# Recommendation tower with an interaction network: GpSimd pre-adds half of two rounds for the row sums, and three operations of the loop change places

## The chip, the cores and the metric

One core of one Trainium2 chip. The metric is the device time of one execution in microseconds (us), the median of several runs.

## The reference

For 512 rows, 40 embedding tables are gathered (32 numbers from each), and two layers of a compressed interaction network run on them; a small network of three matrix products ends it. Cut to what matters:

```python
e = stack([tbl_f[ids[:, f]] for f in range(40)], axis=1)      # 512 x 40 x 32
res = e
for wq, wk, wv, cw in layers:                                 # two layers, 200 outputs each
    phi = einsum('bfk,bgk->bkfg', e * wk, res * wq)           # g: 40, then 200
    alpha = softmax(phi, axis=2)                              # over the 40 f
    x = alpha * transpose(e * wv, (0, 2, 1))[:, :, :, None]
    out = einsum('bkc,cj->bjk', x.reshape(B, 32, -1), cw[0])
    outs.append(out); res = out
z = concatenate(outs, axis=1).sum(axis=-1)
h = relu(concatenate([z, dense_ctx], axis=1) @ W_top1 + b_top1)
y = relu(h @ W_top2 + b_top2) @ W_top3
```

The softmax is over f, so for every row b, k and g there is an exp of 40 numbers, their sum, its reciprocal, and a product.

## The kernel before

All arithmetic is in float32. Work goes in quads: four rows of the batch, 128 quads in all, 4 x 32 (b, k) pairs on the 128 partitions. The program is written by hand, engine by engine, with semaphores between the engines; each engine has a function `turn(t, u, ...)`, and the order of the calls in it is the order of the work. u is the parity of the turn and names one of two buffers. In turn t an engine works on several quads at once: the first layer runs three or four quads ahead, the second layer's products of quad t are made, and quads t-1 and t-2 are finished. `run_turns` calls the turns from -5 on; quads 2 to 123 are in hardware loops of two turns each on all engines but GpSimd. In the turns 2 to 21, 34 to 53 and 66 to 85 the next 128 rows are gathered too (GpSimd's `fetch_some`, ScalarE's `major_some`), 60 turns in all. From turn 34 on each turn also contracts one block of an earlier chunk ("step").

The second layer of a quad, by its names and lines:

- `phi_of` (L873): TensorE makes phi in five rounds r of 8 of the 40 f each, into the four banks of pF. All five rounds use the same banks, so a round's product waits for the exp of the round before.
- `exp_1` (L685): ScalarE takes the exp of a round from pF into `ex`, 128 x 1600.
- `sums_of` (L854): TensorE adds the exps over f by products with the selection matrix `sel`, per round two halves h of the 400 columns and four rows b, 8 products, collected in pS. In the profile every float32 product shows as two records, so a round's sum is 16. Rounds 2, 3, the pair and round 4 are summed, round 4 in the next turn, behind the transposes.
- `add_pair` (L408): GpSimd adds the exps of rounds 0 and 1 into `pair` beforehand, so that TensorE sums the two as one. It waits for round 1's exp.
- `rec_1` (L524), `spread_rec` (L909), `norm` (L539): VectorE takes the reciprocal of the sums, TensorE spreads it over the partitions, VectorE multiplies the exps of the four rows b by it, two from TensorE's spread and two from copies (`copy_rec`, ScalarE, L699). `xsum_of` (L921, L926): TensorE's weighted sums, which `keep_xsum` (ScalarE, L714) copies out.

The first layer of a quad is one tile `x0` of 1600 columns: `make_abc` (L385, L386) and `make_phi0` (GpSimd, L423) make the outer product, `shift0` (VectorE, L593) subtracts a bound that `low` and `guard0` (L579, L586) form, `exp_0` (ScalarE, L725) takes the exp in place, `sum_0` and `rec_0` (VectorE, L510, L517) give the reciprocal of its sums, `scale_x0` (GpSimd, L413, L416) multiplies twice, `turn_x0` (TensorE, L825) transposes into the banks of pF, `keep_x0T` (ScalarE) copies from there, `out0_of` (TensorE, L898) is the product with the layer's weights. `keep_out0` (ScalarE, L691) copies its result, which `z0_of` (TensorE, L815) sums at the start of the next turn. The transposes use the same banks as phi: they stand between the last exp of one turn and round 0's product of the next.

In GpSimd's turn the order is: `make_abc`, `make_phi0`, `make_as`, `make_vsel`, the gathers, `add_pair`, `scale_x0`, and at the end of the loop `load_early` (loads of weights for the last block). In ScalarE's turn round 0's exp comes first, then `exp_0` and `keep_xsum`, then the other rounds with copies between them, and `keep_out0` last. SP's queue does the round trips through memory, among them `load_er` (L256), which waits until `make_abc` is done with the tile.

Of the kernel before, what the change touches and what calls it, by code (L numbers as in the profile page):

```python
# [5 lines left out]
ALU = mybir.AluOpType  # L6
# [74 lines left out]
def cin_tower(nc, ids, tables, dense, wa, wq1, wd, cw0, cw1, w1, b1, w2, b2, w3, consts, x_scratch, out):  # L81
    with ExitStack() as ctx:
# [9 lines left out]
        def dram(name, shape):  # L92
# [89 lines left out]
            ekf_kept e2_kept rows_stored e_turned e_kept er_loaded ea_loaded abc_made as_made amax_made w_made  # L182
            vsel_made phi0_made guard_step phi0_shifted exp0_made sum0_made rec0_made x0_scaled x0_made
            x0_turned x0T_kept out0_made out0_kept z0_made z0_kept c_made c_stored u_loaded xphi_made
            phi_made exp_made pair_made sums_made rec_made rec_spread rec_stored rec_copied mult_made x_summed xsum_kept spilled
            step_loaded step_turned step_kept step_made z1_added early_loaded last_rows dense_moved
            last_turned last_act last_dve last_made last_kept z1_turned z1_kept
            dense_turned dense_kept h1_made h1_kept h1_kept_dve h2_made h2_kept h2_kept_dve y_made y_kept y_stored"""
# [180 lines left out]
        def _(pool):  # L369
# [34 lines left out]
            def add_pair(t, u):  # L404
# [2 lines left out]
                    pool.wait_ge(s["sums_made"], t)  # L407
                pool.tensor_tensor(pair[:], ex[:, u, :, 0, :], ex[:, u, :, 1, :], ALU.add).then_inc(s["pair_made"], 1)  # L408

            def scale_x0(t, u):  # L410
                v = x0[:, u, :].rearrange("p (g f) -> p g f", f=F)
                pool.wait_ge(s["rec0_made"], t + 1)
                pool.tensor_tensor(v, v, rec0[:].unsqueeze(2).to_broadcast([P, F, F]),  # L413
                                   ALU.mult).then_inc(s["x0_scaled"], 1)
                pool.wait_ge(s["x0_scaled"], t + 1)
                pool.tensor_tensor(v, v, abc[:, u, 2, :].unsqueeze(1).to_broadcast([P, F, F]),  # L416
                                   ALU.mult).then_inc(s["x0_made"], 1)
# [19 lines left out]
            def turn(t, u, fetched, chunk):  # L437
                if live(t + 4):
                    make_abc(t + 4, u)
                    make_phi0(t + 4, u)  # L440
                if live(t + 2):
                    make_as(t + 2, u)
                if live(t):
                    make_vsel(t, u)
                if fetched is not None:
                    fetch_some(t, u, *fetched)
                if live(t):
                    add_pair(t, u)
                if live(t + 3):
                    scale_x0(t + 3, 1 - u)  # L450
                if isinstance(t, int) and 124 <= t < QUADS:
                    load_early(t)

# [27 lines left out]
        def _(dve):  # L481
# [31 lines left out]
            def rec_0(t):  # L513
                dve.wait_ge(s["sum0_made"], t + 1)
                if counts(t):
                    dve.wait_ge(s["x0_scaled"], t)
                dve.reciprocal(rec0[:], sum0[:]).then_inc(s["rec0_made"], 1)  # L517
# [78 lines left out]
            def turn(t, u, fetched, chunk):  # L596
                step = chunk is not None and step_of(t)
                if live(t - 1):
                    rec_1(t - 1)
                if step:  # L600
                    add_z1(t, chunk)
                if live(t - 1):
                    norm(t - 1, 1 - u, 0)
                    norm(t - 1, 1 - u, 1)
                if live(t + 3):
                    sum_0(t + 3, 1 - u)
                    rec_0(t + 3)
                if live(t + 4):
                    ends0(t + 4, u)
                if live(t + 1):  # L610
                    max_a(t + 1, 1 - u)
                    make_w(t + 1, 1 - u)
                filling = isinstance(t, int) and t < 0
                if live(t + 2) and not filling:
                    make_c(t + 2)
                if live(t - 1):
                    norm(t - 1, 1 - u, 2)
                    norm(t - 1, 1 - u, 3)
                if live(t + 4):
                    low(t + 4, u)  # L620
                    guard0(t + 4, u)
                    shift0(t + 4, u)
                if live(t + 2) and filling:
                    make_c(t + 2)
# [20 lines left out]
        def _(act):  # L645
# [88 lines left out]
            def turn(t, u, fetched, chunk):  # L734
                step = chunk is not None and step_of(t)
                filling = isinstance(t, int) and t < 0
                if filling and live(t + 3):
                    exp_0(t + 3, 1 - u)
                if live(t + 1):
                    keep_z0(t + 1)  # L740
                if live(t + 2):
                    keep_x0T(t + 2, step)
                if step:
                    keep_step(t)
                for r in range(Q):
                    if live(t):
                        exp_1(t, u, r)
                    if r == 0 and live(t + 3) and not filling:
                        exp_0(t + 3, 1 - u)
                    if r == 0 and live(t - 2):  # L750
                        keep_xsum(t - 2)
                        if isinstance(t, int) and t >= QUADS:
                            move_rows(t - 2)
                    if r in (2, 3) and live(t - 1) and not last_quad(t - 1):
                        copy_rec(t - 1, r - 2)
                    if r == 2 and live(t + 1):
                        split_c(t + 1, 1 - u)
                if live(t + 2):
                    keep_out0(t + 2)
                if fetched is not None:  # L760
                    major_some(u, *fetched)

# [37 lines left out]
        def _(pe):  # L800
# [39 lines left out]

            def sums_of(t, u, r):

                if r == 1:
                    pe.wait_ge(s["pair_made"], t + 1)
                else:
                    pe.wait_ge(s["exp_made"], t * 5 + r + 1)
                if r == 2 and counts(t):
                    pe.wait_ge(s["rec_made"], t)
                if r == 2 and counts(t - 1):
                    pe.wait_ge(s["xsum_kept"], t - 1)  # L850
                for h in range(KH):
                    for b in range(NB):
                        src = pair[:, b, h * G:(h + 1) * G] if r == 1 else ex[:, u, b, r, h * G:(h + 1) * G]
                        ins = pe.matmul(pS[K * b:K * b + K, :], sel[:, h, :], src,  # L854
                                        start=(r == 2 and h == 0), stop=(r == Q - 1 and h == KH - 1),
                                        skip_group_check=True)
                if r == Q - 1:
                    ins.then_inc(s["sums_made"], 1)

            def phi_of(t, u, r, step=False):  # L860
                if r == 0:
# [85 lines left out]
            def turn(t, u, fetched, chunk):  # L947
                step = chunk is not None and step_of(t)
                if live(t + 1):
                    z0_of(t + 1)  # L950
                if live(t + 2):
                    turn_x0(t + 2, u)
                if step:
                    turn_step(t)
                if live(t - 2):
                    xsum_of(t - 2, u, 3)
                if live(t - 1):
                    sums_of(t - 1, 1 - u, Q - 1)
                if live(t):
                    phi_of(t, u, 0, step)  # L960
                if step:
                    contract(t)
                if live(t - 1):
                    spread_rec(t - 1, 0)
                if live(t):
                    phi_of(t, u, 1)
                if live(t + 2):
                    out0_of(t + 2, 0, step)
                if live(t):
                    phi_of(t, u, 2)  # L970
                if live(t + 2):
                    out0_of(t + 2, 1, step)
                if live(t):
                    phi_of(t, u, 3)
                    sums_of(t, u, 2)
                if live(t - 1):
                    xsum_of(t - 1, 1 - u, 0)
                    xsum_of(t - 1, 1 - u, 1)
                if live(t):
                    phi_of(t, u, 4)  # L980
                    sums_of(t, u, 3)
                    sums_of(t, u, 1)
                if live(t - 1):
                    xsum_of(t - 1, 1 - u, 2)

            def drain(t, u):

                turn_step(t)
                xsum_of(t - 2, u, 3)
                sums_of(t - 1, 1 - u, Q - 1)  # L990
                contract(t)
                spread_rec(t - 1, 0)
                clear_x()
                top1_z0((0, 1))
                spread_rec(t - 1, 1)
                xsum_of(t - 1, 1 - u, 0)
                xsum_of(t - 1, 1 - u, 1)
                turn_step(t + 1)
                contract(t + 1)
                xsum_of(t - 1, 1 - u, 2)  # L1000
                top1_z0((2,))
                xsum_of(t - 1, 1 - u, 3)
# [141 lines left out]
```

## Time and profile before

| | |
|---|---|
| median of 3 runs | 2738.14 us (2738.03 to 2741.23) |
| the profiled execution | 2739.15 us |
| its span | 2737.3 us |
| granted clock of TensorE, mean | 0.986 |
| busy: TensorE (PE) | 2573.4 us, 94% |
| TensorE's weight loads (PEld, beside PE) | 2053.0 us, 75% |
| VectorE (DVE) | 2189.8 us, 80% |
| GpSimd (POOL) | 2041.7 us, 75% |
| ScalarE (ACT) | 1678.2 us, 61% |

The profile is of one execution. Busy shares are averages over the span; a wait of an engine is told by what ended it. TensorE's records overlap, since its products are pipelined: the time that a group takes from the engine is read from the chain in order of time, where each piece runs to the start of the next. SPq and the like are the engines' DMA issue.

### The profile page before, as it was taken

To read this page: it belongs to the slowest core of one execution; us is meant where nothing else is said; L and a number is where in the kernel's file an instruction comes from. 1 tells how busy PE (TensorE), PEld (TensorE's weight loads), DVE (VectorE), ACT (ScalarE), POOL (GpSimd) and SP (SyncE) were. 2 spreads that over 40 slices of the span, in tenths; PEclk is the share of its full clock that TensorE was granted. 3 is DMA by queue.
4 is the path that set the end of the run, shared out by engine and by line. 5 is a ranking of instruction groups with operands and counts; after the bars stand their busy time and mean duration, and the time that the engine had idled before them with its cause. 6 is when DMAs were issued, how large, how long until landed. Compare 5 with 4: busy or idle time off the path is not lost.

```text
span 2737.3 us, 103244 instructions
## 1 busy us (share of the span) xinstructions
PE 2573.4 (94%) x42248; PEld 2053.0 (75%) x42248; DVE 2189.8 (80%) x2178; ACT 1678.2 (61%) x2240; POOL 2041.7 (75%) x1220
## 2 busy tenths in 40 slices
PE   0659999999999999999999999999999999999989
PEld 0547777777777878878888888778788888888866
DVE  1458888878888888888888888878888888888852
ACT  1436666666666666666666666666666666666641
POOL 6757888867778888877778888877777777777730
PEclk9889999999999999999999999999999999999989
DMA  3142222222222222232222222223222222222243
GB/s 94 29 129 53 58 54 58 54 72 55 57 63 72 73 70 76 69 87 73 70 72 73 72 73 72 68 63 96 69 73 69 74 66 75 66 76 66 76 119 93
DMA packets 204747, 196.78 MB, mean 72 GB/s; under 512 B 52746, under 2 KB 201706, under 8 KB 204667
## 3 DMA queue, kind: packets, MB, share of 16 engines
q1 hardware_dynamic: 197114, 186.38, 25.3%
q0 software_dynamic: 7168, 9.03, 1.8%
q8 instruction: 55, 0.90, 0.1%
q10 hardware_dynamic: 384, 0.26, 0.1%
q14 instruction: 26, 0.21, 0.0%
HBM read 141.22 MB, written 61.77 MB: 74 GB/s over the span
## 4 chain that ended last, share of the span: by engine, by line
PE 89%; POOL 3%; DVE 2%; DMA 2%; issue 1%; SPq 1%; ACT 1%; ACTq 0%; DVEq 0%; POOLq 0%
PE pO L898 21%; PE pF L873 19%; PE pSX L854 13%; PE pSX L921 13%; PE pF L825 7%; PE pR L909 4%; PE pSX L926 3%; PE pO L886 3%; PE pO L815 2%; DVE rec L524 2%; POOL ex L371 1%; PE pF L838 1%; PE pO L1061 1%; POOL x L416 1%; POOL x L413 1%
## 5 line engine op out<-in xcount | busy, mean ns | idle before, releaser
L685 ACT ACTIVATE ex<-pF 128x1600 f32<-128x1600 f32 x640 | 965.4, 1508 | 704.5 <-PE pF L873 704.5
L539 DVE TENSOR_TENSOR ex<-ex,pR 128x2000 f32<-128x2000 f32 x512 | 1121.5, 2231 | 115.1 <-PE pR L909 86.5
L408 POOL TENSOR_TENSOR pair<-ex 128x1600 f32<-128x1600 f32 x128 | 459.9, 3593 | 306.9 <-ACT ex L685 306.9
L873 PE MATMUL pF<-xphi,wphi 32*128 32x200 f32 x10240 | 617.3, 355 | 36.3 <-ACT ex L685 35.3
L898 PE MATMUL pO<-cw_sb,x0T 124*128 124x200 f32 (+1 forms) x3328 | 635.0, 342 | 1.3 <-ACT x0T L672 1.3
L898 PEld LDWEIGHTS pO<-cw_sb,x0T 124*128 124x128 f32 (+1 forms) x3328 | 556.6, 191 | 62.4 <-issue 60.3
L873 PEld LDWEIGHTS pF<-xphi,wphi 32*128 32x128 f32 x10240 | 418.9, 185 | 176.2 <-issue 102.0
L423 POOL TENSOR_TENSOR x<-abc 128x1600 f32<-128x1600 f32 x128 | 368.6, 2880 | 173.9 <-PE pF L825 173.8
L416 POOL TENSOR_TENSOR x<-x,abc 128x1600 f32<-128x1600 f32 x128 | 464.2, 3626 | 10.0
L921 PE MATMUL pSX<-ex,vsel 128*32 128x200 f32 x8192 | 447.7, 337 | 0.0
L524 DVE RECIPROCAL rec<-pSX 128x200 f32<-128x200 f32 x128 | 180.2, 1408 | 244.8 <-PE pSX L854 244.8
L413 POOL TENSOR_TENSOR x<-x,rec 128x1600 f32<-128x1600 f32 x128 | 369.0, 2883 | 9.4 <-DVE rec L517 2.4
L854 PE MATMUL pSX<-ex,sel 128*32 128x200 f32 x6144 | 339.7, 339 | 0.0
L921 PEld LDWEIGHTS pSX<-ex,vsel 128*32 128x32 f32 x8192 | 243.6, 111 | 81.0 <-issue 7.7
L593 DVE TENSOR_TENSOR x<-x,pR 128x1600 f32<-128x1600 f32 x128 | 233.0, 1821 | 13.5 <-POOL x L423 9.0
L510 DVE TENSOR_REDUCE sum<-x 128x40 f32<-128x1600 f32 x128 | 231.9, 1812 | 14.7 <-ACT x L725 14.7
L825 PE MATMUL pF<-cst,x 128*124 128x128 f32 (+1 forms) x1664 | 212.6, 280 | 25.6 <-POOL x L416 25.6
L854 PEld LDWEIGHTS pSX<-ex,sel 128*32 128x32 f32 x6144 | 163.4, 110 | 93.0 <-issue 61.9
L668 ACT COPY x0T<-pF 124x512 f32<-124x512 f32 x384 | 201.1, 594 | 43.4 <-PE pF L825 43.3
L563 DVE SCALAR_TENSOR_TENSOR wphi<-a_s,a_max,pR 128x640 f32<-128x640 f32 x256 | 214.1, 878 | 16.4 <-DVE a_max L553 0.2
L926 PEld LDWEIGHTS pSX<-ex,vsel 128*32 128x32 f32 x8192 | 179.7, 111 | 41.5
L825 PEld LDWEIGHTS pF<-cst,x 128*124 128x124 f32 (+1 forms) x1664 | 190.3, 145 | 26.2 <-issue 21.5
(102 smaller groups left out, 2346.6 us busy)
## 6 DMA issues: line engine op xcount, KB each, us to landing
rec_bc<-r_rows SPq DMA_DIRECT2D x254, 200.0 KB
c_rows<-c SPq DMA_DIRECT2D x256, 100.0 KB
u<-c_rows SPq DMA_DIRECT2D x128, 200.0 KB, 2.4
cwq<-cw_b SPq DMA_DIRECT2D x96, 195.3 KB
x_scratch<-xsum SPq DMA_DIRECT2D x126, 125.0 KB, 3.5
xq<-x_scratch SPq DMA_DIRECT2D x96, 125.0 KB
r_rows<-rec SPq DMA_DIRECT2D x127, 50.0 KB, 1.9
e_rows<-ekf SPq DMA_DIRECT2D x8, 640.0 KB, 3.9
```

Source lines behind the costliest of these rows:

```text
L408: pool.tensor_tensor(pair[:], ex[:, u, :, 0, :], ex[:, u, :, 1, :], ALU.add).then_inc(s["pair_made"], 1)
L413: pool.tensor_tensor(v, v, rec0[:].unsqueeze(2).to_broadcast([P, F, F]), ALU.mult).then_inc(s["x0_scaled"], 1)
L416: pool.tensor_tensor(v, v, abc[:, u, 2, :].unsqueeze(1).to_broadcast([P, F, F]), ALU.mult).then_inc(s["x0_made"], 1)
L423: pool.tensor_tensor(x0[:, u, :].rearrange("p (g f) -> p g f", f=F), abc[:, u, 1, :].unsqueeze(2).to_broadcast([P, F, F]), abc[:, u, 0, :] ...
L539: dve.tensor_tensor(ex[:, u, b, :, :], ex[:, u, b, :, :], pR[:, b % 2, 0:KH * G].unsqueeze(1).to_broadcast([P, Q, KH * G]), ALU.mult).then ...
L685: nc.scalar.activation(ex[:, u, :, r, :], pF[:, :, 0:KH * G], ACT.Exp).then_inc(s["exp_made"], 1)
L825: ins = pe.transpose(pF[0:n, ch // 4, (ch % 4) * P:(ch % 4 + 1) * P], x0[:, u, ch * ROWS0:ch * ROWS0 + n], ident)
L854: ins = pe.matmul(pS[K * b:K * b + K, :], sel[:, h, :], src, start=(r == 2 and h == 0), stop=(r == Q - 1 and h == KH - 1), skip_group_chec ...
L873: ins = pe.matmul(pF[:, b, h * G:(h + 1) * G], wphi[K * b:K * b + K, u, n:n + P], xphi[K * b:K * b + K, u, h * G:(h + 1) * G], start=True, ...
L898: ins = pe.matmul(pO[:, 0:G], x0T[0:n, ch, :], cw0_sb[0:n, ch, :], start=(ch == 0), stop=(ch == NCH - 1))
L921: pe.matmul(pX[K * c:K * c + K, 0:G], w[:, h * Q + c, :], ex[:, u, b, c, h * G:(h + 1) * G], start=False, stop=False, skip_group_check=True)
L926: ins = pe.matmul(pX[K * c:K * c + K, G:G + part], w[:, h * Q + Q - 1, :], ex[:, u, b, Q - 1, g0:g0 + part], start=False, stop=(b == NB - ...
```

## The change

`add_half`, new on GpSimd behind `scale_x0`, adds the first halves (200 of the 400 columns of each row b) of rounds 2 and 3 into the first halves of `pair`, once TensorE has read the pair sum (semaphore `pair_read`). TensorE's `sums_of` leaves out the first half of rounds 2 and 3, and a new `half_of`, behind round 4's sum in the next turn, sums what GpSimd added (semaphore `half_made`). On ScalarE `exp_0` goes ahead of round 0's exp and `keep_out0` ahead of round 4's. On VectorE `sum_0` and `rec_0` go between the first and the second product. The flags `start` and `stop` of the sums follow the new order.

```diff
@@ gpsimd
+            def add_half(t, u):
+
+                pool.wait_ge(s["exp_made"], t * 5 + 4)
+                pool.wait_ge(s["pair_read"], t + 1)
+                pool.tensor_tensor(pair[:, :, 0:G], ex[:, u, :, 2, 0:G], ex[:, u, :, 3, 0:G], ALU.add
+                                   ).then_inc(s["half_made"], 1)
...
                 if live(t + 3):
                     scale_x0(t + 3, 1 - u)
+                if live(t):
+                    add_half(t, u)
@@ vector
                 if live(t - 1):
                     norm(t - 1, 1 - u, 0)
-                    norm(t - 1, 1 - u, 1)
                 if live(t + 3):
                     sum_0(t + 3, 1 - u)
                     rec_0(t + 3)
+                if live(t - 1):
+                    norm(t - 1, 1 - u, 1)
@@ scalar
+                if live(t + 3) and not filling:
+                    exp_0(t + 3, 1 - u)
                 for r in range(Q):
+                    if r == Q - 1 and live(t + 2):
+                        keep_out0(t + 2)
                     if live(t):
                         exp_1(t, u, r)
-                    if r == 0 and live(t + 3) and not filling:
-                        exp_0(t + 3, 1 - u)
...
-                if live(t + 2):
-                    keep_out0(t + 2)
@@ tensor
-                for h in range(KH):
+                for h in range(1 if r in (2, 3) else 0, KH):
                     for b in range(NB):
                         src = pair[:, b, h * G:(h + 1) * G] if r == 1 else ex[:, u, b, r, h * G:(h + 1) * G]
                         ins = pe.matmul(pS[K * b:K * b + K, :], sel[:, h, :], src,
-                                        start=(r == 2 and h == 0), stop=(r == Q - 1 and h == KH - 1),
-                                        skip_group_check=True)
-                if r == Q - 1:
-                    ins.then_inc(s["sums_made"], 1)
+                                        start=(r == 2), stop=False, skip_group_check=True)
+                if r == 1:
+                    ins.then_inc(s["pair_read"], 1)
+
+            def half_of(t):
+                pe.wait_ge(s["half_made"], t + 1)
+                for b in range(NB):
+                    ins = pe.matmul(pS[K * b:K * b + K, :], sel[:, 0, :], pair[:, b, 0:G], start=False, stop=True,
+                                    skip_group_check=True)
+                ins.then_inc(s["sums_made"], 1)
...
                     sums_of(t - 1, 1 - u, Q - 1)
+                    half_of(t - 1)
```

Three places show how the instructions stand. Lines of the changed program differ from those of the profile by 7 to 17. First TensorE, in the loop over turns 2 to 21, from the last weighted sum to round 0's product, before and with the change:

```order
L846 ISA
L854 MATMUL pSX<-ex,sel 32x200 [waits exp_made]
L854 MATMUL pSX<-ex,sel 32x200 x7
L862 REGISTER_ALU
L863 ISA [waits xphi_made]
L873 MATMUL pF<-xphi,wphi 128x200 [waits x0T_kept,w_made]
```

```order
L857 ISA
L865 MATMUL pSX<-ex,sel 32x200 [waits exp_made]
L865 MATMUL pSX<-ex,sel 32x200 x7
L873 MATMUL pSX<-pair,sel 32x200 [waits half_made]
L873 MATMUL pSX<-pair,sel 32x200 x3
L879 REGISTER_ALU
L880 ISA [waits xphi_made]
L890 MATMUL pF<-xphi,wphi 128x200 [waits x0T_kept,w_made]
```

Four products on `pair`, with a wait of their own, stand between round 4's sum and round 0's product. Second ScalarE, in the same loop, from the end of `keep_x0T` (`x0T<-pF`) to round 1's exp (`ex<-pF`); `x<-x` is `exp_0`:

```order
L672 COPY x0T<-pF 112x128 [waits x0_turned]
L682 REGISTER_ALU
L685 ACTIVATE ex<-pF 128x4x400 [waits x_summed,phi_made]
L724 REGISTER_ALU
L725 ACTIVATE x<-x 128x1600 [waits phi0_shifted]
L714 COPY xsum<-pSX 128x250 [waits spilled,rec_made,x_summed]
L682 REGISTER_ALU
L685 ACTIVATE ex<-pF 128x4x400 [waits phi_made]
```

```order
L682 COPY x0T<-pF 112x128 [waits x0_turned]
L734 REGISTER_ALU
L735 ACTIVATE x<-x 128x1600 [waits phi0_shifted]
L692 REGISTER_ALU
L695 ACTIVATE ex<-pF 128x4x400 [waits x_summed,phi_made]
L724 COPY xsum<-pSX 128x250 [waits spilled,rec_made,x_summed]
L692 REGISTER_ALU
L695 ACTIVATE ex<-pF 128x4x400 [waits phi_made]
```

The first layer's exp and its wait for the shift now stand ahead of round 0's exp. Third GpSimd, a turn that gathers (`stage<-tbl_dram`), from `make_vsel` to the next outer product:

```order
L401 TENSOR_TENSOR vsel<-e_f,wm 128x4x80 [waits x_summed]
L371 DMA stage<-tbl_dram,idx 128x32 x2
L408 TENSOR_TENSOR pair<-ex 128x1600 [waits sums_made,exp_made]
L413 TENSOR_TENSOR x<-x,rec 128x1600 [waits rec0_made]
L416 TENSOR_TENSOR x<-x,abc 128x1600 [waits x0_scaled]
L385 TENSOR_TENSOR abc<-er,w_row 128x40 [waits x0_made,er_loaded]
L386 TENSOR_TENSOR abc<-er,w_row 128x80
L423 TENSOR_TENSOR x<-abc 128x1600 [waits abc_made,x0_turned]
```

```order
L401 TENSOR_TENSOR vsel<-e_f,wm 128x4x80 [waits x_summed]
L371 DMA stage<-tbl_dram,idx 128x32 x2
L408 TENSOR_TENSOR pair<-ex 128x1600 [waits sums_made,exp_made]
L420 TENSOR_TENSOR x<-x,rec 128x1600 [waits rec0_made]
L423 TENSOR_TENSOR x<-x,abc 128x1600 [waits x0_scaled]
L414 TENSOR_TENSOR pair<-ex 128x4x200 [waits pair_read,exp_made]
L385 TENSOR_TENSOR abc<-er,w_row 128x40 [waits x0_made,er_loaded]
L386 TENSOR_TENSOR abc<-er,w_row 128x80
L430 TENSOR_TENSOR x<-abc 128x1600 [waits abc_made,x0_turned]
```

One addition of half the size stands between the second multiplication of `x0` and `make_abc`.

## Rows read from the trace of the kernel before

**Rows 1.** The page's chain of work that ended last, shares by engine.

```profile
PE 89%; POOL 3%; DVE 2%; DMA 2%; issue 1%; SPq 1%; ACT 1%; ACTq 0%; DVEq 0%; POOLq 0%
```

**Rows 2.** Timeline, 1303 to 1326 us: start, duration in us, engine, line; idle time, releaser.

```profile
1303.13 4.38 DVE L539 TENSOR_TENSOR ex<-ex,pR 128x2000 f32<-128x2000 f32 x2 [0.52 <-PE pR L909]
...
1306.07 3.59 POOL L408 TENSOR_TENSOR pair<-ex 128x1600 f32<-128x1600 f32 x1 [3.42 <-ACT ex L685]
...
1307.43 1.81 DVE L510 TENSOR_REDUCE sum<-x 128x40 f32<-128x1600 f32 x1
...
1309.28 0.40 DVE L517 RECIPROCAL rec<-sum 128x40 f32<-128x40 f32 x1
...
1309.76 2.88 POOL L413 TENSOR_TENSOR x<-x,rec 128x1600 f32<-128x1600 f32 x1
...
1312.72 3.62 POOL L416 TENSOR_TENSOR x<-x,abc 128x1600 f32<-128x1600 f32 x1
...
1313.96 1.51 ACT L685 ACTIVATE ex<-pF 128x1600 f32<-128x1600 f32 x1 [1.51 <-PE pF L873]
...
1315.37 0.32 ACT L691 COPY out<-pO 128x200 f32<-128x200 f32 x1
...
1316.17 0.52 PE L815 MATMUL pO<-cst,out 128*100 128x4 f32 x4
1316.26 0.26 DVE L579 TENSOR_SCALAR pR<-abc,ends 128x40 f32<-128x40 f32 x1
...
1316.55 1.61 PE L825 MATMUL pF<-cst,x 128*124 128x128 f32 x13
...
1316.65 0.36 POOL L386 TENSOR_TENSOR abc<-er,w_row 128x80 f32<-128x80 f32 x1
...
1316.85 1.82 DVE L593 TENSOR_TENSOR x<-x,pR 128x1600 f32<-128x1600 f32 x1
...
1319.19 0.86 PE L854 MATMUL pSX<-ex,sel 128*32 128x200 f32 x16
...
1319.98 0.96 PE L873 MATMUL pF<-xphi,wphi 32*128 32x200 f32 x16
...
1321.08 1.50 ACT L685 ACTIVATE ex<-pF 128x1600 f32<-128x1600 f32 x1 [1.86 <-PE pF L873]
...
1322.48 1.53 ACT L725 ACTIVATE x<-x 128x1600 f32<-128x1600 f32 x1
...
1322.64 0.96 PE L873 MATMUL pF<-xphi,wphi 32*128 32x200 f32 x16
...
1324.16 1.52 ACT L685 ACTIVATE ex<-pF 128x1600 f32<-128x1600 f32 x1
1325.22 0.59 SPq L256 DMA_DIRECT2D er<-e_rows  x1
1325.75 3.60 POOL L408 TENSOR_TENSOR pair<-ex 128x1600 f32<-128x1600 f32 x1 [3.50 <-ACT ex L685]
```

**Rows 3.** Timeline of turn 127, ScalarE: rounds 0 and 1, without the first layer.

```profile
2644.43 1.50 ACT L685 ACTIVATE ex<-pF 128x1600 f32<-128x1600 f32 x1 [2.21 <-PE pF L873]
...
2647.02 1.50 ACT L685 ACTIVATE ex<-pF 128x1600 f32<-128x1600 f32 x1 [0.82 <-PE pF L873]
```

**Rows 4.** The chain in order of time, near 1319 us: start, us, what.

```profile
1319.37 0.68 PE pSX L854 x16
```

**Rows 5.** Groups of GpSimd by line: busy us, mean ns of one.

```profile
L393 POOL TENSOR_TENSOR a_s<-ea,ws 128x80 f32<-128x80 f32 x128 | 45.5, 356 | 0.0
```

**Rows 6.** Timeline of GpSimd in turns that fetch, 868 to 888 us.

```profile
868.13 3.59 POOL L408 TENSOR_TENSOR pair<-ex 128x1600 f32<-128x1600 f32 x1 [1.16 <-ACT ex L685]
...
880.31 2.88 POOL L423 TENSOR_TENSOR x<-abc 128x1600 f32<-128x1600 f32 x1 [1.15 <-PE pF L825]
...
887.82 3.59 POOL L408 TENSOR_TENSOR pair<-ex 128x1600 f32<-128x1600 f32 x1 [1.23 <-ACT ex L685]
```

**Rows 7.** Timeline at the end of the loop, TensorE.

```profile
2662.45 0.79 PE L838 MATMUL pF<-cst,xq 128*125 128x128 f32 x2 [2.95 <-DMA cwq<-cw_b]
```

More of the change, by code:

```diff
@@ L184, in cin_tower @@
             x0_turned x0T_kept out0_made out0_kept z0_made z0_kept c_made c_stored u_loaded xphi_made
-            phi_made exp_made pair_made sums_made rec_made rec_spread rec_stored rec_copied mult_made x_summed xsum_kept spilled
+            phi_made exp_made pair_made pair_read half_made sums_made rec_made rec_spread rec_stored rec_copied mult_made x_summed xsum_kept spilled
             step_loaded step_turned step_kept step_made z1_added early_loaded last_rows dense_moved
@@ L990, in drain @@
                 sums_of(t - 1, 1 - u, Q - 1)
+                half_of(t - 1)
                 contract(t)
```

## The prediction

> **What bounds the kernel now.** I read the chain of waits first. TensorE holds 89% of it [rows 1]: look for a stage of any other engine with a share, there is none. That says where the time lies, not what a change is worth, so the timeline of one turn of the loop came next. Follow one loop through it [rows 2]: GpSimd starts the pair sum at 1306.07, as soon as round 1's exp is there; multiplies the first layer's tile twice; ends at 1312.72 + 3.62 = 1316.34. TensorE starts the transposes of that tile at 1316.55, goes on to round 0's product at 1319.98; ScalarE takes its exp at 1321.08; round 1's product starts at 1322.64, its exp at 1324.16; GpSimd starts the next pair sum at 1325.75. That is 10.27 + 0.21 + 3.43 + 1.10 + 1.56 + 1.52 + 1.59 = 19.68 us, the whole turn. So TensorE's own row of work and this loop through GpSimd and ScalarE are equally long: a gain on one shows only if the other shrinks too. From here on "turn" is this turn, and the steps below are put on both.
>
> The forecast is made against the profiled execution, 2739.15 us with a span of 2737.3; the median of the runs shown is 2738.14, so 1 us lower. About 0.2%, 5.5 us, is what a measurement can tell from no change.
>
> **TensorE's products.** The 16 records of one round's sum take 0.68 us of the chain [rows 4]; in the timeline they show 0.86, which is overlap with what follows. Rounds 2 and 3 lose half of theirs, 2 x 0.34 = 0.68 us less per turn. The added product reads GpSimd's half: 8 records, 0.34 us more. For TensorE alone that is 0.34 us per turn. But the places differ. What goes lies between round 3's product and the transposes, where the GpSimd part of the loop runs beside it; what comes lies between the transposes and round 0's product, in the loop itself. So the loop becomes 0.34 us longer, not shorter, by this edit alone.
>
> **ScalarE's order.** Now round 0's exp (1321.08) is followed by the first layer's (1322.48, 1.53 us) and only then, at 1324.16, by round 1's, although its product began at 1322.64 [rows 2]. Where no first layer is left to do, round 1's exp starts 2647.02 - 2644.43 = 2.59 us after round 0's, with the copy of the sums still between them [rows 3]; in the full turn it is 3.08. The move takes 0.49 us out of the loop. It costs nothing if the first layer's exp fits ahead of round 0's: ScalarE waits there 1.86 us for TensorE [rows 2], which will be about 0.34 more with the added product ahead; the exp takes 1.53. It needs the shifted tile, which VectorE ends at 1316.85 + 1.82 = 1318.67 [rows 2], before ScalarE's wait begins at 1319.22. If that cover goes, each 0.1 us by which VectorE is late puts round 0's exp back.
>
> **VectorE's order.** The two products end at 1307.5, the sum is done at 1309.24, its reciprocal at 1309.68; GpSimd starts its multiplication at 1309.76 [rows 2]. With a pair sum that starts 0.5 us earlier, GpSimd would stand waiting for it; one product of 4.38 / 2 = 2.19 us is put behind, which makes the reciprocal 2.2 us earlier. The sum needs the first layer's exp, which is done before round 0's by the step above. The second product now ends at 1307.5 + 1.81 + 0.40 = 1309.7; its readers, TensorE's second weighted sum and ScalarE's second copy of the reciprocals, stand behind round 3's product and exp, so after 1310. The work behind it on VectorE is not moved. Cost: none; without this move most of ScalarE's 0.49 us would be lost.
>
> **out0's copy.** TensorE reads it at 1316.17; the copy runs 1315.37 to 1315.69 behind the last exp [rows 2]. With TensorE 0.68 us earlier it would be wanted at 1315.49. Ahead of the last exp ScalarE waits 1.51 us [rows 2], so 0.32 us of copy is hidden there. Cost nothing, and it avoids 0.2 us.
>
> **GpSimd's half.** The trace has no sum of 800 elements. The nearest rows are the pair sum, 1600 elements in 3.59 us [rows 2], and a product of 80 in 0.356 [rows 5]: those are the bounds, and the straight line between them, 2.13 ns an element, gives 0.356 + 720 x 0.00213 = 1.89 us, which I take since both are two-input operations. The Trainium skill (GPSIMD Engine Reference, Engine selection) would have such an addition on VectorE, GpSimd being about twice as slow; the trace agrees on the ratio, 3.59 against 1.82 us for 1600 elements [rows 2]. By that rule the addition is a loss of 0.9 us where both engines have work, and the sum below would be gone; by the idle time of rows 6 it is hidden, and the sum stays.
>
> The half stands behind the two multiplications and ahead of the next tile's abc. What it waits for, round 3's exp and TensorE's read of the pair sum, stands in TensorE's order ahead of out0's product at 1316.17 and is over when GpSimd is free at 1316.34; its own reader comes behind the last round's sum, 1319.19 + 0.68 = 1319.87, while it ends near 1318.3 [rows 2]. Behind it are queued abc, the outer product of the tile after next, a_s, vsel, and in 60 turns two gathers, then the next pair sum. SP's load of er waits for abc, now at 1316.65, some 2 us later then; SP issues it at 1325.22 [rows 2], so 6 us remain. In a turn with gathers GpSimd idles 1.15 + 1.23 us of 19.69 [rows 6], so it is occupied for 17.31; with 1.89 and a gap of 0.10 that is 19.30. It fits, with little to spare.
>
> **The sum.** The loop: - 0.49 (exp), + 0.34 (added product) = - 0.15 us. In the full turn the transposes start 0.21 us after GpSimd is done [rows 2]; TensorE will be there 0.68 us sooner and GpSimd 0.5, so TensorE now waits for GpSimd alone, and some 0.04 us of that 0.21 should go: - 0.19 us per turn. For 125 turns that is 24 us; the last three have no first layer and follow TensorE, 3 x 0.34 = 1 us. Together - 25: 2739.15 - 25 = 2714 for the profiled execution, **2713 us** as a median. The end of the loop is open by 3 us either way: TensorE waits 2.95 us there for step loads [rows 7], and the half stands ahead of GpSimd's early weight loads in the last turns, so that they collide with other transfers than now.
>
> **The rivals.**
> - GpSimd becomes the bound in the turns with gathers. Its occupied 17.31 us plus the half reaches the forecast turn of 19.49 at a half of 2.08 us, and today's turn at 2.27. At 2.27 only the other 65 turns gain: 65 x 0.19 = 12, 2726 us. Its bound of 3.59 would make 60 turns 1.3 us longer, 2738 + 79 - 12 = 2805. For it: four separate pieces of 200 in the operand. Against: the pair sum has four as well. 0.13.
> - TensorE alone decides: if GpSimd's part follows more closely than I think, 128 x 0.34 = 43 us, 2695. Against: x0's second multiplication ends only 0.21 us before the transposes start. 0.06.
> - Round 1's exp does not come earlier, because the copy of the sums right ahead of it waits for VectorE's reciprocal. Then the added 0.34 us stays in the loop: 125 x 0.34 = + 42, 2780. Against: the turn without a first layer has that order, and 2.59 us [rows 3]. 0.05.
> - It ends slower through VectorE. Its small operation at 1316.26 and the shift behind it (1316.85) now run beside the half; today GpSimd is then in short operations or idle. If GpSimd's addition held up that small operation until it ends, near 1318.3 - 0.5 = 1317.8, the shift would end 1.55 us later, at 1320.2; the first layer's exp, now at the head of ScalarE's row, would end at 1321.8, where round 0's exp is due at 1320.9. It decides from 0.65 us of delay on; at 1.55 the turn is 0.9 - 0.19 = 0.7 us longer, + 89 us, 2827. Against: today the small operation starts while GpSimd's second multiplication still runs, and takes 0.26 us all the same. The Trainium skill (SBUF — State Buffer, Who interferes with whom) tells of such a lock between the two engines: who comes first holds the shared port for its whole instruction. By its conditions, two inputs in SBUF or a two-port mode, a VectorE operation with its output in PSUM should be free; the 0.26 us agrees, but no row has this pair side by side for long. 0.06.
> - The edits cancel and nothing measurable is left, 2738: the 0.15 us of the loop is small against what a new wait on TensorE may cost. 0.06.
>
> **How the numbers follow.** Forecast 0.64, with its own range from 0.10 us a turn and a bad end (2728) to 0.23 and a good end (2705). All five rivals together 0.36. Faster: 0.64 + 0.06 + 0.10 of the first rival's 0.13 = 0.80. Same: 0.06 + 0.03 = 0.09. Slower: 0.05 + 0.06 = 0.11. Range for 8 in 10: 2703 to 2729, the forecast's own and most of the first rival's.
>
> **What would show it.** Right: round 1's exp 2.6 us after round 0's; the pair sum 4.2 us after it instead of 4.67; TensorE waiting about 0.1 us for GpSimd ahead of the transposes; a turn of about 19.45 to 19.5; the half near 1.9 us; idle time of GpSimd ahead of the pair sum in gather turns nearly gone, but not TensorE waiting for it. Wrong: idle time of ScalarE ahead of the first layer's exp that ends with VectorE's shift and runs past TensorE's product; TensorE waiting for the half; a pair sum that starts behind the gathers and not with round 1's exp.

## The result and the profile after

The changed kernel takes 2695.72 us (median of 4 runs, 2691.32 to 2697.8) against 2738.09 for the kernel before: a ratio of 0.984, 95% interval 0.982 to 0.986, that is 42 us less. The forecast was 25 us less. The profiled execution took 2697.37 us with a span of 2695.6.

The chain of work that ended last, shares by engine, on the changed kernel's page; it answers to [rows 1]:

```profile
PE 86%; POOL 3%; DMA 3%; DVE 2%; issue 2%; SPq 1%; ACT 1%; DVEq 0%; ACTq 0%; POOLq 0%
```

TensorE again, and again the line does not say what a change is worth. Two groups of GpSimd and ScalarE on the same page (busy us, mean ns of one, idle time before):

```profile
L695 ACT ACTIVATE ex<-pF 128x1600 f32<-128x1600 f32 x640 | 963.8, 1506 | 623.1 <-PE pF L890 623.0
...
L414 POOL TENSOR_TENSOR pair<-ex 128x800 f32<-128x800 f32 x128 | 242.9, 1897 | 48.1 <-PE pSX L865 48.1
```

The half takes 1897 ns; the forecast said 1.89 us. Now the timeline of one turn of the changed kernel, start, duration, engine, line, idle time and releaser; it answers to [rows 2], with line numbers that are 7 to 17 higher (`add_half` L414, `scale_x0` L420 and L423, `rec_0` L526, the transposes L835, `half_of` L873, the exps of the rounds L695 and of the first layer L735):

```profile
1284.01 1.50 ACT L695 ACTIVATE ex<-pF 128x1600 f32<-128x1600 f32 x1 [0.48 <-PE pF L890]
...
1286.59 1.50 ACT L695 ACTIVATE ex<-pF 128x1600 f32<-128x1600 f32 x1 [0.82 <-PE pF L890]
...
1288.17 3.60 POOL L408 TENSOR_TENSOR pair<-ex 128x1600 f32<-128x1600 f32 x1 [2.70 <-ACT ex L695]
...
1289.74 0.40 DVE L526 RECIPROCAL rec<-sum 128x40 f32<-128x40 f32 x1
...
1291.73 2.88 POOL L420 TENSOR_TENSOR x<-x,rec 128x1600 f32<-128x1600 f32 x1
...
1294.69 3.63 POOL L423 TENSOR_TENSOR x<-x,abc 128x1600 f32<-128x1600 f32 x1
...
1298.28 1.89 POOL L414 TENSOR_TENSOR pair<-ex 128x800 f32<-128x800 f32 x1
...
1298.48 1.61 PE L835 MATMUL pF<-cst,x 128*124 128x128 f32 x13
...
1298.87 0.25 DVE L588 TENSOR_SCALAR pR<-abc,ends 128x40 f32<-128x40 f32 x1
...
1301.31 1.54 ACT L735 ACTIVATE x<-x 128x1600 f32<-128x1600 f32 x1 [0.16 <-DVE x L602]
...
1301.80 0.52 PE L873 MATMUL pSX<-pair,sel 128*32 128x200 f32 x8
...
1303.35 1.50 ACT L695 ACTIVATE ex<-pF 128x1600 f32<-128x1600 f32 x1 [0.50 <-PE pF L890]
```

Round 1's exp starts 1286.59 - 1284.01 = 2.58 us after round 0's (3.08 before), the pair sum 4.16 (4.67 before). The first layer's reciprocal is done at 1290.14, well before GpSimd wants it at 1291.73, and GpSimd goes from one operation to the next with 0.08 us between them at most. `scale_x0` ends at 1298.32, 14.31 us after round 0's exp; before it was 14.92 (table below). TensorE starts the transposes 0.16 us later, and no wait is noted there; the forecast had named a wait of about 0.1 us at this place. The whole turn is 1303.35 - 1284.01 = 19.34 us.

The chain in order of time (start, us, what) prices TensorE's two sums in this turn; it answers to [rows 4]:

```profile
1301.30 0.68 PE pSX L865 x16
1301.98 0.34 PE pSX L873 x8
```

Round 4's sum still has 16 records and 0.68 us; the half has 8 and 0.34. Each of rounds 2 and 3 now has 8 records where it had 16, so together 0.68 us less. GpSimd in a turn that gathers, answering to [rows 6]:

```profile
847.13 1.91 POOL L414 TENSOR_TENSOR pair<-ex 128x800 f32<-128x800 f32 x1
...
856.29 3.59 POOL L408 TENSOR_TENSOR pair<-ex 128x1600 f32<-128x1600 f32 x1 [0.30 <-ACT ex L695]
...
866.39 1.90 POOL L414 TENSOR_TENSOR pair<-ex 128x800 f32<-128x800 f32 x1
```

From half to half 19.26 us; GpSimd waits 0.30 of them ahead of the pair sum, and what ends that is ScalarE's exp, not the gathers. So it is occupied for 18.96.

For the comparison below, some numbers for each kernel, in us, taken from the traces: the mean distance between the starts of round 0's exps of neighbouring turns, by stage. "`x0` done" is the end of GpSimd's second multiplication and "transposes" the start of TensorE's first product of them, both counted from round 0's exp of the turn, means over the turns 88 to 123.

| kernel | turn, 4 to 20 (gathers) | turn, 22 to 32 | turn, 88 to 123 | `x0` done | transposes | transposes to next exp |
|---|---|---|---|---|---|---|
| before | 19.42 | 19.42 | 19.64 | 14.92 | 15.15 | 4.49 |
| changed | 19.09 | 19.09 | 19.30 | 14.30 | 14.47 | 4.83 |
| half alone | 19.64 | 19.65 | 19.89 | 14.91 | 15.04 | 4.85 |
| order alone | 19.42 | 19.42 | 19.64 | 14.31 | 15.15 | 4.49 |
| VectorE's order back | 19.64 | 19.64 | 19.90 | 14.92 | 15.04 | 4.85 |
| first layer's exp back | 19.57 | 19.57 | 19.79 | 14.80 | 14.93 | 4.85 |
| changed, `x0` cut | 19.09 | 19.09 | 19.30 | 10.95 | 14.47 | 4.83 |
| before, `x0` cut | 19.42 | 19.46 | 19.64 | 11.56 | 15.15 | 4.49 |

The turn went from 19.64 to 19.30, by 0.34 us, and by as much, within 0.01, in the two stages ahead of it in the table. From the first turn's round 0 exp to that of turn 127 it is 2536.19 us before (108.24 to 2644.43) and 2495.29 after (108.16 to 2603.45): 40.9 of the 41.8 us by which the span shrank. The rest is the end of the kernel, where TensorE's wait for step loads was 2.95 us [rows 7]. On the timeline of the changed kernel it is 0.54:

```profile
2618.37 0.48 PE L848 MATMUL pF<-cst,xq 128*125 128x128 f32 x2 [0.54 <-DMA cwq<-cw_b]
```

From round 0's exp of turn 127 to the end of the span it is 92.1 us, 92.9 before: most of the shorter wait is taken up by other transfers.

So the sign was as forecast, and each move did its part, but a turn gained 0.34 us instead of 0.19. That is what TensorE's own row gives up, the rival "TensorE alone decides" with its 2695 us. The experiments ask why the loop through GpSimd and ScalarE did not hold it back.

### The profile page after: what moved, and what is told of

It is laid out like the page before. It is cut to its first block, busy times and chain, and to the rows that moved or that the text cites. A ratio compares the mean times of both kernels' runs of the same rounds, so it can differ in the third digit from the quotient of the medians.

```text
span 2695.6 us, 101514 instructions
## 1 busy us (share of the span) xinstructions
PE 2527.3 (94%) x41224; PEld 2018.1 (75%) x41224; DVE 2189.4 (81%) x2178; ACT 1708.1 (63%) x2240; POOL 2268.5 (84%) x1348
## 4 chain that ended last, share of the span: by engine, by line
PE 86%; POOL 3%; DMA 3%; DVE 2%; issue 2%; SPq 1%; ACT 1%; DVEq 0%; ACTq 0%; POOLq 0%
PE pO L915 21%; PE pF L890 19%; PE pSX L938 13%; PE pSX L865 10%; PE pF L835 7%; PE pR L926 4%; PE pSX L943 3%; PE pO L903 3%; PE pO L825 2%; DVE rec L533 2%; PE pSX L873 2%; POOL ex L371 1%; PE pO L1080 1%; PE pF L848 1%; POOL x L423 1%
## 5 line engine op out<-in xcount | busy, mean ns | idle before, releaser
L695 ACT ACTIVATE ex<-pF 128x1600 f32<-128x1600 f32 x640 | 963.8, 1506 | 623.1 <-PE pF L890 623.0
L423 POOL TENSOR_TENSOR x<-x,abc 128x1600 f32<-128x1600 f32 x128 | 463.9, 3625 | 10.0
L420 POOL TENSOR_TENSOR x<-x,rec 128x1600 f32<-128x1600 f32 x128 | 368.9, 2882 | 2.4 <-DVE rec L526 2.4
L414 POOL TENSOR_TENSOR pair<-ex 128x800 f32<-128x800 f32 x128 | 242.9, 1897 | 48.1 <-PE pSX L865 48.1
L865 PE MATMUL pSX<-ex,sel 128*32 128x200 f32 x4096 | 251.2, 340 | 0.0
L835 PE MATMUL pF<-cst,x 128*124 128x128 f32 (+1 forms) x1664 | 211.7, 279 | 26.7 <-POOL x L423 26.6
L735 ACT ACTIVATE x<-x 128x1600 f32<-128x1600 f32 x128 | 197.1, 1540 | 33.4 <-DVE x L602 28.9
```

The source lines that it names most:

```text
L695: nc.scalar.activation(ex[:, u, :, r, :], pF[:, :, 0:KH * G], ACT.Exp).then_inc(s["exp_made"], 1)
L835: ins = pe.transpose(pF[0:n, ch // 4, (ch % 4) * P:(ch % 4 + 1) * P], x0[:, u, ch * ROWS0:ch * ROWS0 + n], ident)
L865: ins = pe.matmul(pS[K * b:K * b + K, :], sel[:, h, :], src, start=(r == 2), stop=False, skip_group_check=True)
```

## The experiments

The theory behind the forecast: two rows of work set the turn, TensorE's own and the loop through GpSimd and ScalarE, and both were equally long. Rival one: TensorE alone sets it, and the three moves are idle. Rival two: the loop alone sets it. "Half" stands for `add_half`, `half_of` and the shortened sums.

**Half alone.** The changed kernel with the three orders of before:

```diff
-                if live(t + 3) and not filling:
-                    exp_0(t + 3, 1 - u)
                 for r in range(Q):
-                    if r == Q - 1 and live(t + 2):
-                        keep_out0(t + 2)
                     if live(t):
                         exp_1(t, u, r)
+                    if r == 0 and live(t + 3) and not filling:
+                        exp_0(t + 3, 1 - u)
...
+                if live(t + 2):
+                    keep_out0(t + 2)
...
                     norm(t - 1, 1 - u, 0)
+                    norm(t - 1, 1 - u, 1)
                 if live(t + 3):
                     sum_0(t + 3, 1 - u)
                     rec_0(t + 3)
-                if live(t - 1):
-                    norm(t - 1, 1 - u, 1)
```

> GpSimd's half and TensorE's shorter sums alone; ScalarE, VectorE and the copy of out0 in the order of before. Two rows (TensorE's own work and the loop through GpSimd and ScalarE are equally long, a gain needs both): the added product stays in the loop, + 0.31 us for 125 turns, 2738 + 39 = 2777. Loop alone: the same. TensorE alone: 128 x 0.34 = 43 us less, 2695, as the whole change.

Measured: 2765.52 us, ratio 1.0114 (1.0092 to 1.0136): slower by 28 us. TensorE has 0.34 us less to do per turn and the kernel still loses. Its waits (engine, line, waited for; us in total, times, longest):

```profile
PE pF L834 <- POOL x L423: 76.2, 123, 19.8
```

and the place in one turn of its timeline:

```profile
1326.17 3.63 POOL L423 TENSOR_TENSOR x<-x,abc 128x1600 f32<-128x1600 f32 x1
...
1329.93 1.63 PE L834 MATMUL pF<-cst,x 128*124 128x128 f32 x13 [0.47 <-POOL x L423]
```

TensorE now stands 0.47 us ahead of the transposes until GpSimd's second multiplication ends, and this in every turn (123 times; the longest, 19.8, belongs to the fill). `x0` is done where it was, 14.91 us after round 0's exp. Behind the transposes the added product costs 0.36 (4.49 to 4.85 in the table), but the turn grows by 0.25 us only: TensorE, which now waits for `x0`, starts the transposes 0.13 us after it is done, where it took 0.23 before. So the loop had 0.1 us of room in the kernel before, and the two rows were not quite equally long. "TensorE alone", as a rule for both kernels, falls.

**Order alone.** The kernel before with the three moves, without the half:

```diff
+                if live(t + 3) and not filling:
+                    exp_0(t + 3, 1 - u)
                 for r in range(Q):
+                    if r == Q - 1 and live(t + 2):
+                        keep_out0(t + 2)
...
                     norm(t - 1, 1 - u, 0)
-                    norm(t - 1, 1 - u, 1)
                 if live(t + 3):
                     sum_0(t + 3, 1 - u)
                     rec_0(t + 3)
+                if live(t - 1):
+                    norm(t - 1, 1 - u, 1)
```

> The three moves on ScalarE and VectorE alone, without the half. Two rows: the loop gets some 0.6 us of slack, TensorE's row stays as it is and is full, 2735 to 2738. TensorE alone: the same. Loop alone (TensorE has slack enough): 0.5 us for 125 turns less, 2676.

Measured: 2737.26 us, ratio 0.9998 (0.9987 to 1.0009): no change, as the two rows have it. One turn:

```profile
1318.78 1.50 ACT L686 ACTIVATE ex<-pF 128x1600 f32<-128x1600 f32 x1 [0.42 <-PE pF L874]
...
1321.37 1.50 ACT L686 ACTIVATE ex<-pF 128x1600 f32<-128x1600 f32 x1 [0.82 <-PE pF L874]
...
1322.95 3.59 POOL L408 TENSOR_TENSOR pair<-ex 128x1600 f32<-128x1600 f32 x1 [2.99 <-ACT ex L686]
...
1329.46 3.63 POOL L416 TENSOR_TENSOR x<-x,abc 128x1600 f32<-128x1600 f32 x1
...
1333.93 1.61 PE L826 MATMUL pF<-cst,x 128*124 128x128 f32 x13
```

Round 1's exp 2.59 us and the pair sum 4.17 us after round 0's, as in the changed kernel; GpSimd is done at 1333.09, 0.84 before TensorE starts the transposes, with no wait. The loop has become shorter by 0.6 us, and nothing came of it, since TensorE's row is as long as ever: 19.64. "The loop alone" falls too.

**VectorE's order back**, and **first layer's exp back**: the changed kernel with one move undone each.

```diff
                     norm(t - 1, 1 - u, 0)
+                    norm(t - 1, 1 - u, 1)
                 if live(t + 3):
                     sum_0(t + 3, 1 - u)
                     rec_0(t + 3)
-                if live(t - 1):
-                    norm(t - 1, 1 - u, 1)
```

> The change with VectorE's order put back (first layer's sum behind the second product). Two rows: the reciprocal comes 8.3 us after round 0's exp, GpSimd's pair sum is done at 7.76, so it waits about 0.6 us, and the turn becomes 0.6 us longer: 2696 + 75 = 2771. TensorE alone: GpSimd has slack, 2696.

```diff
-                if live(t + 3) and not filling:
-                    exp_0(t + 3, 1 - u)
                 for r in range(Q):
...
                         exp_1(t, u, r)
+                    if r == 0 and live(t + 3) and not filling:
+                        exp_0(t + 3, 1 - u)
```

> The change with the first layer's exp behind round 0's again. Two rows: round 1's exp and the pair sum 0.5 us later, the transposes too, 2696 + 0.52 x 125 = 2761. TensorE alone: 2696.

Measured: 2762.21 us (1.0101, 1.0081 to 1.0121) and 2751.47 us (1.0051, 1.003 to 1.0071), so 66 and 56 us above the changed kernel: either undone move takes more than the whole gain. With VectorE's order back:

```profile
1315.99 3.60 POOL L408 TENSOR_TENSOR pair<-ex 128x1600 f32<-128x1600 f32 x1 [2.71 <-ACT ex L694]
...
1319.70 0.40 DVE L526 RECIPROCAL rec<-sum 128x40 f32<-128x40 f32 x1
...
1320.19 2.88 POOL L420 TENSOR_TENSOR x<-x,rec 128x1600 f32<-128x1600 f32 x1 [0.60 <-DVE rec L526]
...
1326.90 1.63 PE L834 MATMUL pF<-cst,x 128*124 128x128 f32 x13 [0.47 <-POOL x L423]
```

The pair sum comes early and ends at 1319.59, but the reciprocal starts only at 1319.70; GpSimd stands 0.60 us for it, and TensorE 0.47 ahead of the transposes. `x0` is done at 14.92, as in the kernel before: ScalarE's gain is lost to the last hundredth. The forecast said that without this move most of ScalarE's 0.49 us would be lost; so it was. With the first layer's exp back:

```profile
1309.38 1.50 ACT L695 ACTIVATE ex<-pF 128x1600 f32<-128x1600 f32 x1 [2.12 <-PE pF L890]
...
1312.46 1.52 ACT L695 ACTIVATE ex<-pF 128x1600 f32<-128x1600 f32 x1
...
1314.06 3.59 POOL L408 TENSOR_TENSOR pair<-ex 128x1600 f32<-128x1600 f32 x1 [3.20 <-ACT ex L695]
...
1315.12 0.40 DVE L526 RECIPROCAL rec<-sum 128x40 f32<-128x40 f32 x1
...
1317.61 2.88 POOL L420 TENSOR_TENSOR x<-x,rec 128x1600 f32<-128x1600 f32 x1
...
1320.56 3.62 POOL L423 TENSOR_TENSOR x<-x,abc 128x1600 f32<-128x1600 f32 x1
```

Round 1's exp is again 3.08 us after round 0's, the pair sum 4.68. The reciprocal is done at 1315.52, two microseconds before GpSimd wants it, and here is what the forecast had missed: `x0` is done 14.80 us after round 0's exp, not 14.92. VectorE's move by itself is worth 0.11 us, beside what it protects.

**Copy back.** The changed kernel with `keep_out0` last in ScalarE's turn:

```diff
                 for r in range(Q):
-                    if r == Q - 1 and live(t + 2):
-                        keep_out0(t + 2)
...
+                if live(t + 2):
+                    keep_out0(t + 2)
```

> The change with out0's copy behind the last exp again. The copy would end 14.05 us after round 0's exp and TensorE's product on it starts at 14.09 in the changed kernel: 0 to 0.1 us per turn, 2696 to 2708, by the two rows and by TensorE alone alike; 2696 if the copy is hidden at either place.

Measured: 2697.65 us (0.9858, 0.9842 to 0.9875), the changed kernel within what can be told apart, and the same turn. On its timeline:

```profile
1296.22 0.32 ACT L701 COPY out<-pO 128x200 f32<-128x200 f32 x1
...
1296.68 0.52 PE L825 MATMUL pO<-cst,out 128*100 128x4 f32 x4
```

The copy runs 1296.22 to 1296.54 behind the last exp and TensorE reads at 1296.68: in time. The move is idle. The forecast gave it 0.2 us to avoid: it had TensorE's read 0.68 us earlier and left the copy where it was. But the last exp comes earlier too: 12.23 us after round 0's in this kernel, 12.57 before, so of the 0.48 us between the copy's end and the read in [rows 2] (1315.69 and 1316.17) 0.14 are left.

**`x0` cut**, in the changed kernel and in the one before: GpSimd's second multiplication works on 40 of 1600 elements and leaves out the rest.

```diff
-                pool.tensor_tensor(v, v, abc[:, u, 2, :].unsqueeze(1).to_broadcast([P, F, F]),
+                pool.tensor_tensor(v[:, 0:1, :], v[:, 0:1, :], abc[:, u, 2, :].unsqueeze(1).to_broadcast([P, 1, F]),
```

> The change with GpSimd's second multiplication of the first layer's tile cut to 40 of its 1600 elements, so that the loop is over 3 us shorter. TensorE alone, or two rows with TensorE's not the shorter: nothing is gained, 2691 to 2696. Loop alone: TensorE's slack shows, 0.1 to 0.2 us per turn, 2671 to 2683.

> The kernel before with the same cut (second multiplication on 40 of 1600 elements). TensorE's row full before too: 2733 to 2738. If the loop set the time before: several tenths of a us per turn, 2700 or less.

Measured: 2683.88 us (0.9801, 0.9785 to 0.9817) and 2725.14 us (0.9957, 0.994 to 0.9973), 12 and 11 us less than their kernels: lower than expected of a full row of TensorE in both, and the first close to what was expected of the loop alone. The totals mislead, though. The first exp of the second layer starts at 99.65 us in the cut changed kernel and at 108.16 in the changed one (99.75 and 108.24 for the kernel before): 8.5 us lie in the fill ahead of the loop, where TensorE does wait for `x0`; the rest lies in single turns (turn 82 is 2.4 us shorter in the cut changed kernel) and, for the kernel before, also in the end of the kernel. In the loop, on the timeline of the cut changed kernel:

```profile
1326.07 0.27 POOL L423 TENSOR_TENSOR x<-x,abc 128x40 f32<-128x40 f32 x1
...
1329.86 1.62 PE L835 MATMUL pF<-cst,x 128*124 128x128 f32 x13
```

GpSimd is done with `x0` at 1326.34, 3.5 us before the transposes, and the 36 turns from 88 on take 694.91 us against 694.93; for the kernel before 707.08 against 707.10. So in the loop TensorE's own row sets the turn in both kernels. In the changed kernel the loop through GpSimd stands right behind it: the first weight load of the transposes starts 0.04 us earlier with the loop 3 us shorter, their first product at 14.47 us in both.

**Twice.** The half made twice, once into a spare tile:

```diff
+                pool.tensor_tensor(spare[:, :, 0:G], ex[:, u, :, 2, 0:G], ex[:, u, :, 3, 0:G], ALU.add)
                 pool.tensor_tensor(pair[:, :, 0:G], ex[:, u, :, 2, 0:G], ex[:, u, :, 3, 0:G], ALU.add
                                    ).then_inc(s["half_made"], 1)
```

> The change with the half's addition made twice (once into a spare tile), which puts 1.9 us more on GpSimd. The first rival of the prediction (GpSimd the bound in the 60 turns that gather): they are 1.6 to 1.9 us longer, and in the other 65 TensorE waits 0.3 to 0.4 us for the half: 2696 + 60 x 1.75 + 65 x 0.35 = 2824. If GpSimd has room for it: 2696.

Measured: 2809.34 us, ratio 1.0263 (1.0246 to 1.028), 114 us above the changed kernel. The turn is 20.82 us in the turns 34 to 52, which gather, where the changed kernel has 19.30 (+ 1.51), and 19.61 in the turns 88 to 123 (+ 0.31). GpSimd in a turn that gathers:

```profile
876.38 0.94 POOL L372 DMA_INDIRECT stage<-tbl_dram,idx  x1 [0.30 <-issue]
877.34 3.60 POOL L409 TENSOR_TENSOR pair<-ex 128x1600 f32<-128x1600 f32 x1
```

No idle time is left ahead of the pair sum: GpSimd is the bound there. In the other turns it is TensorE's wait for the half; the view of waits counts it over the whole kernel:

```profile
PEld pSX L875 <- POOL pair L416: 70.9, 123, 1.4
```

So a half of 1.9 us fits, with 0.3 us to spare in turns with gathers; 1.9 more do not fit anywhere. An estimate from this for a pre-addition of both halves, which was not run: in the turns without gathers it would end about as late as the second addition here, so 0.31 us of waiting would stand against the 0.34 us that it would save on TensorE.

## Why the forecast was right in direction and short by 17 us

- **Two rows: right. Equally long: to 0.1 us only.** Half alone shortens TensorE's row and loses 28 us; order alone shortens the loop and gives 0; together they give 42. But the forecast's 19.68 us for the loop run from one pair sum's start to the next, and such a sum is the turn for any loop, with whatever room its steps hold. The room lay in the step of 0.21 us between GpSimd's end and the transposes: with `x0` done 0.61 us earlier (order alone) they start at the same 15.15 us, so TensorE had not been held by `x0` there. The views of waits agree: TensorE waits for `x0` 4 times in the kernel before (three of them in the fill) and in the changed kernel, 123 times with half alone (above) and 122 with VectorE's order back, here in this order without half alone:

```profile
PE pF L825 <- POOL x L416: 25.6, 4, 19.8
```

```profile
PE pF L835 <- POOL x L423: 26.6, 4, 19.8
```

```profile
PE pF L834 <- POOL x L423: 76.0, 122, 19.8
```

The loop's own length can be read where it is the limit. Half alone has 19.89; less the 0.34 of the added product that is 19.55 for the kernel before, beside TensorE's 19.64. VectorE's order back has 19.90; less the 0.62 by which that move and ScalarE's bring `x0` forward (14.92 to 14.30) that is 19.28 for the changed kernel, beside 19.30.

- **TensorE's products: right.** - 0.68 + 0.34 = - 0.34 us per turn for TensorE alone, and the turn went down by 0.34.
- **ScalarE's order: right.** 0.49 forecast, 0.50 to 0.51 measured (`x0` done at 14.80 with the move undone, 14.30 with it; pair sum at 4.67 before, 4.16 after). ScalarE waits 0.16 us for VectorE's shift ahead of the first layer's exp (1301.31), as the rival through VectorE feared, but it is done before TensorE's product is.
- **The step that failed: the sum of the loop,** "- 0.49 (exp), + 0.34 (added product)" and then "some 0.04 us": - 0.19. Measured, in the same terms: - 0.51 for the exp, - 0.11 for VectorE's move, - 0.06 between `x0` and the transposes, + 0.34 for the added product: - 0.34. The term that failed is VectorE's move. It was booked as "cost: none" and a protection, so at nothing in the sum; but GpSimd stood some 0.1 us for the reciprocal in every turn before, and [rows 2] show it: the pair sum ends at 1306.07 + 3.59 = 1309.66 and the multiplication starts at 1309.76, where in the changed kernel it starts at the pair sum's end. The timeline notes no idle time this short. The second, smaller fault is the 0.21 us ahead of the transposes: the forecast kept 0.17 of it in the loop, and where TensorE does wait for `x0` it is 0.13. With both the loop came down to 19.28 us and not to the forecast's 19.45. So "TensorE now waits for GpSimd alone" did not come true: the loop does not become the limit, TensorE's row stays it, and the kernel gained that row's 0.34 us in some 125 turns, 42.
- **The rival "TensorE alone decides", at 0.06,** named the outcome and gave 2695. Its condition, "if GpSimd's part follows more closely than I think", is what happened, by 0.17 us. In the end the two rows stand at 19.28 and 19.30 us, so close that which of them came last could not have been told from sums good to 0.1 us; 0.64 against 0.06 was too sure.
- **GpSimd's half: right.** 1.897 us for 1.89. The occupied time in a turn with gathers was forecast at 19.30 and is 18.96: small gaps went that the sum had kept, 0.14 us between the second multiplication and `make_abc`, which the half now fills, 0.10 ahead of the first multiplication, and the 0.10 that was added for the half itself. The Trainium skill (GPSIMD Engine Reference, Engine selection) would have put the addition on VectorE. The ratio of speeds that it names, about two, is that of [rows 2] (3.59 against 1.82 us), yet TensorE does not wait for the half, since GpSimd stood idle 2.70 us ahead of the pair sum at 1288.17 even with the half in its row (0.30 in a turn with gathers); its lower speed cost nothing here.
- **The lock between VectorE and GpSimd: refuted.** VectorE's small operation at 1298.87 runs its 0.25 us beside the half, which began at 1298.28 and lasts to 1300.17. That agrees with the condition that the Trainium skill (SBUF — State Buffer, Who interferes with whom) gives for VectorE operations with at most one input in SBUF and outside the two-port modes. Over all turns, 121 of the 128 wholly within a half (min/median/max in ns, first and last start):

```profile
L588 DVE TENSOR_SCALAR pR<-abc,ends x128: 252/255/263, 63.3 to 2543.2; 128x40 f32<-128x40 f32 x128
```

- **out0's copy: idle.** Forecast as hidden, with 0.2 us to avoid; there was nothing to avoid, as the copy's own place moved too.
- **The end of the loop** was left open by 3 us either way; it gained 0.8.

## What to carry to other kernels

The distance from an operation to the same operation a turn later is the turn for every loop, so it does not show which loop is the limit; look for the waits in its steps. Where an engine's own work and a loop through other engines are about equally long, no edit shows its worth alone: put each on both rows, sum each row by itself, and give the outcome in which the other row is the limit a chance that fits how well the sums are known. Before costing a move at nothing, look whether its engine's end and the next engine's start leave a tenth of a microsecond between them, even where the profile notes no idle time. To learn which of two rows is the limit, cut one of them short on purpose and read the distance of turns, not the total.

## What the runs showed of the hardware that was not expected

GpSimd's sum of 800 elements takes 1.897 us and that of 1600 takes 3.59 to 3.60: by these two 2.12 ns an element and a fixed part of 0.2 us; the inputs of both lie in four separate pieces. An operation of GpSimd that waits for the one ahead of it on the same engine starts 0.08 us after its end (1291.73 + 2.88 = 1294.61 and 1294.69 in the changed kernel), and 0.14 us in the case of `make_abc` in the kernel before; one that does not wait starts at that end or, on the timeline, a little before it (1298.32 and 1298.28). A VectorE operation with its output in PSUM was not held up by GpSimd's addition of two inputs: it lay wholly within the half in 121 of its 128 executions, and all took 252 to 263 ns.
